# Reordering ScalarE's image sums around its comparison, with one image sum moved to VectorE

### Which function is being tuned?

```python
def _L0_conv_ref(x, kernel):
    xq = ste_sign(x)
    kq = ste_sign(kernel)
    ...
    out = jax.lax.conv_general_dilated(xq, rhs, window_strides=(1, 1), padding='SAME', feature_group_count=C, ...)
    return out
def _gn(v, G=32, eps=1e-5):
    g = v.reshape(B_, H_, W_, G, C_ // G)
    m = jnp.mean(g, axis=(1, 2, 4), keepdims=True)
    s = jnp.var(g, axis=(1, 2, 4), keepdims=True)
    return ((g - m) / jnp.sqrt(s + eps)).reshape(v.shape)
...
x = x + _L0_conv_ref(_gn(x), L0_conv_kernel)
x = x + _L1_conv_ref(_gn(x), L1_conv_kernel)
return x
```

### What does the change do?

From step 2 on, ScalarE sums one image of pair p+3, makes the comparison, and then sums the other image; before, it summed both ahead of the comparison. Steps 0 and 1 keep their order. Image 9, until now summed by ScalarE at the end of step 1, is summed by VectorE after the bits of pair 1 and ahead of its adds, and the matmul that needs it waits on VectorE's semaphore.

```diff
-DVE_SUMMED = (1, 3, 5)
+DVE_SUMMED = (1, 3, 5, 9)
...
-                sum_images(summed, summed + PAIR)
-                summed += PAIR
+                needed = PAIR if p < SLOTS else PAIR - 1
+                sum_images(summed, summed + needed)
                 if p + SLOTS < PAIRS:
                     compare((p + SLOTS) * PAIR + 1)
+                sum_images(summed + needed, summed + PAIR)
+                summed += PAIR
                 if p == 1:
                     sum_images(summed, summed + PAIR)
                     summed += PAIR
...
                 for half in range(HALVES):
                     bit1(p, half)
+                if p == 1:
+                    sum_image(9)
                 for part in vector_parts(p):
                     add(p, part)
...
-                    if p == 0:
-                        pe.wait_ge(dve_sum_ready, len(DVE_SUMMED))
+                    if (p + SLOTS) * PAIR + 1 in DVE_SUMMED:
+                        pe.wait_ge(dve_sum_ready, DVE_SUMMED.index((p + SLOTS) * PAIR + 1) + 1)
```

### What did one profiled run look like?

The page is one execution under the profiler, slowest core; times in us unless marked ns, Lnnn a source line. Parts: engine busy times, 40 slices in busy tenths (PEclk is TensorE's granted clock), DMA queues, the critical chain, the costliest instruction groups (busy, mean ns, idle before and its releaser), DMA issues.

```text
span 185.0 us, 5413 instructions; the slowest of 8 cores (182.0 to 185.0 us)
## 1 busy us (share of the span) xinstructions
PE 169.3 (92%) x1643; PEld 153.8 (83%) x1643; DVE 164.6 (89%) x306; ACT 151.8 (82%) x293; POOL 108.3 (59%) x160
## 2 busy tenths in 40 slices
PE   6969697999999999999999999999999999999900
PEld 2348587999999999999999999999999999999700
DVE  6975687999999999999999999999999999999920
ACT  3725789999999999999999999999999999956200
POOL 3795743686666666666566666666666666661400
PEclk9996999999999999999999999999999999999995
DMA  5999999999999999999999999999999999998681
GB/s 137 241 252 253 253 282 253 282 254 243 329 323 288 359 333 278 356 317 251 357 347 329 336 322 301 290 306 360 340 340 312 344 397 363 355 334 304 226 268 47
DMA packets 9740, 54.85 MB, mean 296 GB/s; under 512 B 1619, under 2 KB 1622, under 8 KB 9714
## 3 DMA queue, kind: packets, MB, share of 16 engines
q1 hardware_dynamic: 9472, 54.13, 94.6%
q10 hardware_dynamic: 242, 0.41, 0.6%
HBM read 28.19 MB, written 26.31 MB: 295 GB/s over the span
## 4 chain that ended last, share of the span: by engine, by line
PE 80%; DMA 5%; issue 3%; ACT 3%; DVE 3%; SPq 1%; ACTq 0%; POOL 0%; DVEq 0%; POOLq 0%
PE slots L681 77%; PE slots L655 3%; DMA bands<-band_rows 2%; DMA band_rows<-rows 2%; ACT unread L455 1%; ACT unread L465 1%; DVE pairs L612 1%; DMA row_taps<-k 1%; DVE signs L605 1%; SPq L281 1%; DVE rows L266 0%; PE slots L641 0%; ACT compared L492 0%; DVE means L597 0%; DVE row_taps L545 0%
## 5 line engine op out<-in xcount | busy, mean ns | idle before, releaser
L681 PE MATMUL slots<-signs,bands 113*128 113x224 bf16 x1536 | 157.4, 260 | 3.7 <-DVE signs L605 2.3
L681 PEld LDWEIGHTS slots<-signs,bands 113*128 113x128 fp8e4 x1536 | 144.9, 99 | 12.0 <-issue 4.7
L605 DVE SCALAR_TENSOR_TENSOR signs<-slots,pairs 112x448 bf16<-112x448 f32 x128 | 79.3, 683 | 0.5 <-PE slots L655 0.4
L612 DVE TENSOR_TENSOR pairs<-pairs,slots 112x448 f32<-112x448 f32 x126 | 71.9, 616 | 0.0
L455 ACT ACTIVATE unread<-pairs 112x896 bf16<-112x896 f32 x61 | 57.3, 947 | 2.9 <-DMA pairs<-x 1.5
L465 ACT ACTIVATE unread<-slots 112x896 bf16<-112x896 f32 x60 | 54.4, 912 | 5.3 <-PE slots L681 4.7
L429 POOL TENSOR_SCALAR steep<-pairs,means 112x896 bf16<-112x896 f32 x30 | 30.3, 1011 | 33.4 <-DVE means L597 33.4
L492 ACT ACTIVATE compared<-pairs,means 112x896 bf16<-112x896 f32 x30 | 31.0, 1035 | 3.2 <-DVE means L597 3.2
L369 POOL TENSOR_SCALAR signs<-steep 112x896 bf16<-112x896 bf16 x30 | 28.4, 948 | 4.6 <-POOL steep L429 4.6
L369 POOL TENSOR_SCALAR signs<-compared 112x896 bf16<-112x896 bf16 x30 | 28.6, 952 | 0.0
L386 POOL TENSOR_TENSOR pair_sums<-pair_sums,conv_sums 112x2 f32<-112x2 f32 x30 | 5.8, 195 | 16.8 <-ACT unread L465 16.8
(11 more groups left out here) (41 smaller groups left out, 30.2 us busy)
## 6 DMA issues: line engine op xcount, KB each, us to landing
pairs<-x SPq DMA_DIRECT2D x32, 784.0 KB, 26.8
out<-pairs SPq DMA_DIRECT2D x30, 784.0 KB, 27.1
bands<-band_rows SPq DMA_DIRECT2D x12, 148.7 KB
out<-pairs SPq DMA_DIRECT2D x3, 392.0 KB, 5.2
band_rows<-rows SPq DMA_DIRECT2D x4, 152.2 KB
out<-pairs ACTq DMA_DIRECT2D x1, 392.0 KB, 7.5
bands<-band_rows SPq DMA_DIRECT2D x4, 74.6 KB
bands<-band_rows SPq DMA_DIRECT2D x4, 74.2 KB
```

Source lines behind the costliest of these rows:

```text
L605: nc.vector.scalar_tensor_tensor(sign_of(1, i, channels), slot_of(i)[:, channels, :], minus_mean1(i), item(i)[:, channels, :], ALU.subtrac ...
L612: nc.vector.tensor_tensor(where, where, taken, ALU.subtract).then_inc(added, 1)
L681: last = nc.tensor.matmul(slots[:, p % SLOTS, c, 0:PAIR * W], bands[:, g % BAND_RING, at:at + M], signs[layer][:, p % RING, c, :, dx:dx + ...
```

### How long did it take before?

| what | value |
|---|---|
| time, median of 3 runs | 189.31 us (189.16 to 191.77) |
| the profiled execution's own time | 186.91 us |
| its span on the slowest core | 185.0 us (cores: 182.0 to 185.0) |
| granted TensorE clock, all cores | 0.969 to 0.990 |
| TensorE matmul (PE) busy | 169.3 us (92%) |
| VectorE (DVE) busy | 164.6 us (89%) |
| ScalarE (ACT) busy | 151.8 us (82%) |
| GpSimd (POOL) busy | 108.3 us (59%) |
| ScalarE's image sum L455, one | 947 ns (x61) |
| ScalarE's comparison L492, one | 1035 ns (x30) |
| VectorE's image sum L576, one | 1057 ns (x3) |

### What was expected?

The prediction took VectorE and TensorE to fill the old 4.86 us step and a 5.10 us loop from copy to copy to bound the new one: 189.3 + 6.5 - 0.2 = 195.6 us, between 193.2 and 198.2.

### Did it help?

Slower: a run takes 2.5% more time than it did.

| what | before | after |
|---|---|---|
| time, median | 189.24 us (188.21 to 191.77, 4 runs) | 193.45 us (192.41 to 194.88, 4 runs) |
| ratio | | 1.0247, 95% interval 1.0144 to 1.035 |
| the profiled execution's own time | 186.91 us | 192.41 us |
| its span on the slowest core | 185.0 us | 190.9 us |
| granted TensorE clock, all cores | 0.969 to 0.990 | 0.972 to 0.991 |

The account below looks back on a forecast made before the run.

Parts of the forecast that it names:

- The loop's length: Copy to comparison, image sum, convolution sums, averaging matmul, next copy: 0.31, 0.95, 0.93 and 2.91 us, 5.10 us a step.
- The sum over 27 steps: From copy 2 to copy 29, each step 0.24 us over the present 4.86 us: 27 x 0.24 = 6.5 us.
- The step that failed: Whole program: what the steps between copies add, less image 9's gain, was carried fully into the time, 189.3 to 195.6 us.
- Image 9 on VectorE: Steps 1 and 2: ScalarE free 0.93 us earlier, VectorE 1.06 us more ahead of the adds; 0.2 us of gain.
- A lower granted clock: TensorE, waiting for the means in every step, might get a lower clock, adding to the time; no size given.
- The strongest way to end not slower: Links overlap about 0.2 us more, loop fits into 4.9 us, about 190 us; chances: faster 0.03, within 2% 0.10.

### Why was the prediction right in its direction and loop, and high in its sum?

**The main cause.** From step 2 on (a step is the work on one pair) the comparison waits for VectorE's copy of the means, and the new order puts an image sum between the comparison and the two convolution sums on ScalarE. Those sums lead through GpSimd's total and TensorE's averaging matmul to the next copy. This loop takes 5.10 to 5.17 us, more than the 4.86 us of a step in which VectorE and TensorE were full, and runs 27 times: the copy of pair 2 to that of pair 29 took 139.3 us instead of 132.0 (means of the cores). With the old order put back and VectorE's sum of image 9 kept, the step was 4.86 us again and the time 1.0042 of before (0.9992 to 1.0093). With the comparison ahead of both image sums, the same work in another order, the step grew by one more image sum, to 6.09 us, and the time of its one execution to 219.7 us.

**The loop's length, forecast as 5.10 us from links read in waiting steps of the old profile,** held within 0.01 us up to the copy of pair 7. From the copy of pair 8 on most steps were 5.16 to 5.17 us, since the last link, convolution sum to copy, took 2.98 us instead of 2.91. That link was read from a step ahead of pair 8; from pair 8 on GpSimd has a second wait before its total, long met, which costs 0.06 us inside the loop. With the two waits exchanged, so that the met one comes first, the steps were 5.10 us there as well. "Perfetto Trace Analysis" of the Trainium skill, section "Identifying Dependency Chains", says that an instruction that waits on several engines may have further semaphore instructions put ahead of it; the wait of 0.80 us that became 0.86 agrees with that, though the profile does not show such an instruction itself.

**The sum over 27 steps, 6.5 us,** was a little low: they grew by 7.3 us. The second wait adds 22 x 0.06 = 1.3 us, and three steps were a little longer still; on the other side the kernel before had longer steps of its own, and its 27 steps took 132.0 us and not 27 x 4.86 = 131.2.

**The step that failed: that all that is added between the copies appears at the end.** The medians differ by 4.2 us, not by the forecast 6.3. The interval of the measured ratio, 1.0144 to 1.035, still holds the forecast ratio of 195.6 / 189.3 = 1.033, so that the times alone do not show the miss; the parts of the profiled executions do. In the kernel before, stores were still queued when the computing was done: its cores ended 4.2 to 8.1 us after their last store's issue, 6.1 in the mean. The changed kernel computes more slowly while the stores drain, and its cores end 4.2 us after it, so 1.9 us of the loss come back. With the stores of four late pairs left out, the kernel before got faster (187.04 us, ratio 0.9886, 0.9822 to 0.995) and the changed one did not (193.91 us, with them 193.45); the distance between them was then 6.9 us, near the 7.3 of the steps. The prediction took the kernel before to be bound by VectorE and TensorE up to its end and left the last store's landing out of the sum. The page of before showed that landing, 7.5 us, against 5.2 for the three half stores on SyncE, and DMA engines that were busy for nine tenths or more in almost every slice until shortly before the end (one digit for each of 40 slices):

```profile
DMA  5999999999999999999999999999999999998681
...
out<-pairs SPq DMA_DIRECT2D x3, 392.0 KB, 5.2
```

"DMA: Bandwidth & Descriptors" of the Trainium skill, section "Issuing engines are not separate DMA queues", says that transfers issued from different engines run on the same 16 DMA engines; the last store, issued by ScalarE behind SyncE's stores, took 7.5 us before and 3.5 after, which agrees.

**That 193.45 us lies in the stated range, 193.2 to 198.2, is in part luck.** It is 0.25 us above the lower end, and executions of one kernel lie 2 us and more apart. The steps came out above the forecast and the end below it, and the two misses worked against each other.

The rest between 5.5 us (the profiled executions) and 4.2 us (the medians) is within the spread of executions and was not followed further.

**Image 9 on VectorE was given 0.2 us.** It shortened the step from the copy of pair 1 to that of pair 2 by 0.45 us (6.03 to 5.58). No run shows it in the time: with the old order put back, four to five steps in each core were longer than 4.86 us, most by 0.3, oftener than in the kernel before, and took it away again. Three of these are stops of VectorE of 0.30 us after the copies of pairs 9, 17 and 25, in all eight cores; the changed kernel has them too and the kernel before has none. What causes them stays open.

**A lower granted clock, named as a further risk, did not come.** TensorE was busy for 39.07 of the 40 us from 100 to 140 us, where it had been busy for all 40 before, and its granted clock stayed at 1.00, the 2.4 GHz level, in every stretch from 60 us on that holds these steps.

**The strongest way to end not slower, links that overlap by 0.2 us more than in the waiting steps, fell:** they took 0.31, 0.95, 0.93 and 2.98 us, as long as read there or longer.

### What carries over to other kernels?

Before an instruction that waits for another engine is moved up in a queue that runs in order, list what stands behind it there, and follow that to where it feeds the wait again: if the links add up to more than the busiest engine's step, that sum is the new step. Read the links start to start in steps where the engines really waited, and with the same waits as the steps that are to be forecast. Then look at the end of the program: where the last store lands long after its issue, a part of what the computing loses or gains there does not show in the time.

### What did the hardware show that was not expected?

- A wait that is already met still costs when it stands after the one that is waited for: GpSimd's idle time before its total went from 0.80 to 0.86 us at the pair from which a second wait stands there, and was 0.80 throughout with the two exchanged.
- A TensorE that comes to stop in every step can keep its granted clock at 1.00. It did so in the changed kernel, and also with the comparison ahead of both image sums, where its averaging matmul waited 1.02 us for GpSimd in each 6.09 us step and the clock was 1.00 from 60 to 200 us. In one core of the kernel before, in which a load came late, TensorE stood still once from 131.7 to 133.1 us, and the clock fell: it was 0.50, the 1.2 GHz level, from 135 to 138 us, and 48 convolution matmuls took 6.45 us instead of 4.88.

```profile
133.08 0.74 PE L681 MATMUL slots<-signs,bands 113*128 113x224 bf16 x6 [1.38 <-POOL signs L369]
...
134.19 6.45 PE L681 MATMUL slots<-signs,bands 113*128 113x224 bf16 x48
```
